# Three blocks of 16 rows instead of four in the stacks of q and k

### Which function is being tuned?

```python
q = (x @ Wq.T + bq).reshape(b, s, h, dh) * cos(rot)
k = (x @ Wk.T + bk).reshape(b, s, h, dh) * sin(rot)
scores = einsum('bshd,bthd->bhst', q, k) / sqrt(dh) * spiral_weight
attn = softmax(scores, axis=-1)
out = einsum('bhst,bthd->bshd', attn, v)
```

### Which lines change?

The two lists say at which rows hi and lo of q, and of k, are put. hi·hi, hi·lo and lo·hi remain, lo·lo is dropped. Rows 48 to 63, which no load fills any more, are filled once with zeros, by two transfers that copy rows 64 to 79 after VectorE's memset has zeroed those. SyncE issues them in the step in which the loads of element 0 go out, behind these, and waits for both memsets first. The first `scores1` waits for them.

```diff
-STACK_AT = (((0, 32), (16, 48)), ((0, 16), (32, 48)))
+STACK_AT = (((0, 16), (32,)), ((0, 32), (16,)))
+STACK_PARTS = 3
...
-        STACK_LOADS = 16 * 2 * 4
+        STACK_LOADS = 16 * 2 * STACK_PARTS
...
                         sp.dma_start(tokens(x1_dram, n4), x1[:]).then_inc(s["x1_stored"], 16)
+                if m.n == 1:
+                    unused = slice(DH * STACK_PARTS, 4 * DH)
+                    sp.wait_ge(s["rest_zero"], 2)
+                    for st in (q_st, k_st):
+                        sp.dma_start(st[unused].bitcast(F32), st[4 * DH:5 * DH].bitcast(F32)).then_inc(s["rest_zero"], 16)
                 if n0 and n0.n + 1 < B:
...
                 if h % 8 == 0:
-                    ge(pe, s["rest_zero"], 2)
+                    ge(pe, s["rest_zero"], 2 + 2 * 16)
                     pe.wait_ge(stacked[n.p][h // 8], (n.pair + 1) * STACK_LOADS)
```

### What did one profiled run look like?

How to read it: one execution, slowest core, us unless ns; L and a number is a source line. 1 busy time by engine, 2 the same in 40 slices (tenths; PEclk the granted TensorE clock), 3 DMA queues, 4 the chain that set the end, 5 groups by cost and what they waited for, 6 DMA issues and landing times. The chain is left out here.

```text
span 1115.2 us, 24642 instructions
## 1 busy us (share of the span) xinstructions
PE 894.7 (80%) x7421; PEld 821.9 (74%) x7421; DVE 859.5 (77%) x2278; ACT 642.8 (58%) x1377; POOL 660.2 (59%) x874
## 2 busy tenths in 40 slices
PE   5379999999999999884007777999999999566662
PEld 5368888888888888774006677999999999565662
DVE  4756888888888888875026888999889899368887
ACT  3246777777777777562115666777777777422220
POOL 4222246666666666667702767777777777534544
PEclk9589999999999999995558999999999999687887
DMA  5797889989999999733259985666666664388884
GB/s 142 86 105 109 125 138 182 180 180 180 181 181 182 182 182 171 173 112 121 102 185 309 303 266 172 195 198 192 184 188 185 180 189 115 114 291 295 300 284 173
DMA packets 149011, 204.40 MB, mean 183 GB/s; under 512 B 19875, under 2 KB 125581, under 8 KB 148880
## 3 DMA queue, kind: packets, MB, share of 16 engines
q1 hardware_dynamic: 123120, 147.47, 56.4%
q0 software_dynamic: 21408, 51.18, 15.4%
q10 hardware_dynamic: 4352, 4.20, 1.1%
HBM read 96.52 MB, written 80.80 MB: 159 GB/s over the span
## 5 line engine op out<-in xcount | busy, mean ns | idle before, releaser
L1156 POOL DMA_INDIRECT yk_scratch<-y_sb,iw x254 | 270.4, 1064 | 127.8 <-ACT y_sb L1214 53.4
L1414 PE MATMUL ps_gu<-x_hi,gu_s 128*96 128x256 f32 x1272 | 276.9, 303 | 49.2 <-DVE act L1395 39.9
L1414 PEld LDWEIGHTS ps_gu<-x_hi,gu_s 128*96 128x96 f32 x1272 | 197.7, 174 | 52.2 <-issue 38.6
L309 POOL DMA_INDIRECT xs_scratch<-rows,slot_u x192 | 193.0, 1005 | 59.5 <-issue 54.5
L613 DVE TENSOR_REDUCE mx<-ps 128x2 f32<-128x512 f32 x256 | 174.9, 685 | 55.9 <-PE ps L861 53.4
L462 ACT ACTIVATE pt<-ps 128x512 f32<-128x512 f32 x256 | 153.0, 608 | 85.6 <-PE ps L875 79.7
L1414 PE MATMUL ps_gu<-x_lo,gu_s 128*96 128x256 f32 x636 | 186.7, 294 | 0.0
L873 PE MATMUL ps<-q_st,k_st 128*128 128x256 f32 x512 | 139.0, 294 | 5.8 <-ACT pt L462 5.0
L875 PE MATMUL ps<-nmx,sel 128*128 128x256 f32 x512 | 132.5, 281 | 0.0
L861 PE MATMUL ps<-k_st,q_st 128*128 128x256 f32 x512 | 114.9, 306 | 17.6 <-DVE k_st L772 14.2
L1414 PE MATMUL ps_y<-wd_s,a_hi 96*128 96x256 f32 x636 | 123.2, 287 | 7.0 <-DVE a_lo L1398 5.1
(11 more groups left out here) (199 smaller groups left out, 2073.5 us busy)
## 6 DMA issues: line engine op xcount, KB each, us to landing
xin<-xs_scratch SPq DMA_DIRECT2D x127, 264.0 KB
wres<-yk_scratch SPq DMA_DIRECT2D x16, 1536.0 KB, 6.8
wres<-in_wall SPq DMA_DIRECT2D x7, 1280.0 KB, 6.8
xs_scratch<-padt SPq DMA_DIRECT2D x33, 264.0 KB, 4.1
q_st<-qk_hi SPq DMA_DIRECT2D x64, 128.0 KB
k_st<-qk_hi SPq DMA_DIRECT2D x64, 128.0 KB
q_st<-qk_lo SPq DMA_DIRECT2D x64, 128.0 KB
k_st<-qk_lo SPq DMA_DIRECT2D x64, 128.0 KB
```

The source lines that it names most:

```text
L309: g.indirect_dma_start(out=xs_dram, out_offset=bass.IndirectOffsetOnAxis(ap=slot_u[:, n.p, j, k:k + 1], axis=0), in_=rows[:, n.p, j, k], i ...
L1156: g.indirect_dma_start(out=yk_dram, out_offset=bass.IndirectOffsetOnAxis(ap=iw[:, c % IB, i, 0:1], axis=0), in_=y_sb[:, c % YB, i], in_off ...
L1414: ins = t.matmul(out, a, b, start=start and i == 0, stop=stop and i == len(terms) - 1)
```

### How long did it take before?

| what | before |
|---|---|
| time, median of 3 runs | 1112.26 us (1110.6 to 1114.92) |
| profiled execution: its time, its span | 1116.9 us, 1115.2 us |
| TensorE busy | 894.7 us (80%) |
| VectorE busy | 859.5 us (77%) |
| ScalarE busy | 642.8 us (58%) |
| GpSimd busy | 660.2 us (59%) |
| transfers of 1,536 KB, `wres<-yk_scratch`, x16 | median 6.8 us from issue to landing |
| transfers into `q_st` and `k_st` | 256, of 128 KB each |

### What was expected?

The prediction took TensorE to bound the steady part, leaving the opening to decide. It summed 1112.3 + 8.5 (zeroing transfers) - 4.2 (ScalarE's vanished wait) = 1116.5 us, range 1110.5 to 1121.

### Did it help?

Change in run time: +0.73%.

| | before | changed |
|---|---|---|
| time, median of 12 runs each | 1113.2 us (1110.6 to 1117.85) | 1122.49 us (1119.42 to 1125.35) |
| ratio, 95% interval | 1 | 1.0073 (1.0058 to 1.0088), about 8.1 us slower |
| profiled execution: its time, its span | 1116.9 us, 1115.2 us | 1121.16 us, 1119.2 us |

The steady part first: busy time by stretch of the changed kernel (columns as in rows 1).

What follows compares the result with a forecast made beforehand.

Steps and rivals of the forecast that it cites:

- The steady part gains nothing: Attention, some 14 of 16 elements: TensorE busy 29.15 of 30 us, so a quarter fewer transfers bring next to nothing.
- The transfers come on top: Opening: element 0's loads have landed, first scores wait for the second memset, and the two new transfers start behind it.
- The zeroing costs 8.5 us: Opening, before the first scores: the two zeroing transfers, with their issues, add 8.5 us to the path.
- Two bounds: Opening, zeroing data: 9.4 us at 112 GB/s or 4.5 us at the 1,536 KB transfers' pace, plus two 0.60 us issues.
- The first bound: Opening: zeroing at the stack loads' 112 GB/s, 9.4 us of data, 10.6 us with the two issues.
- 4.2 us come back: ScalarE's evacuation for element 2: its 4.23 us wait for element 1's last load goes, giving 4.2 us back.
- The way to a slower result that was named: Zeroing at stack-load pace, 10.6 us, and TensorE finding another wait, nothing back: 1123 us; chance of slower 0.37.
- The forecast of no change: Whole kernel: 1116.5 us, no change by the half-per-cent bound, though on the slow side; chance 0.56.
- the mis-sized term: Opening path: the 8.5 us added for the two zeroing transfers.

### Why was the prediction wrong?

The main cause of the outcome: the two transfers that zero rows 48 to 63 stand between VectorE's second memset and the first scores, and while they run no engine works (0 us busy from 45 to 55 us). In the changed kernel the first scores start 12.60 us after that memset, before they started 0.06 us after it. These transfers alone, added to the kernel before with its 16 loads a step, made it 0.98% slower (0.68 to 1.28), 10.9 us. The smaller loads alone, with rows 48 to 63 filled under the memsets by stale data in place of zeros, made it 0.32% faster (0.15 to 0.49), 3.6 us. The whole change measured 0.73% (0.58 to 0.88), 8.1 us.

- **The steady part gains nothing: right.** The transfers' share fell from 0.92 to 0.73 in the same stretch, and TensorE stayed busy for 29.1 of 30 us, at a granted clock of 1.00 before and after. The delay that the change leaves early in attention, 7.9 us, is 8.1 us at the last element.
- **The transfers come on top, since the loads of element 0 have landed before the memset ends: right.** In the changed kernel the transfers move 0 GB/s from 35 to 40 us, and the first scores are released by the second zeroing transfer.
- **The zeroing costs 8.5 us: this is the step that failed.** It measured 12.5 us. Two bounds stood in the sum, 10.6 us by the pace of the stack loads and 5.7 us by that of a load from HBM over 128 partitions, and a value between them was taken without a reason for the middle. The first bound was the right neighbour: the stack loads, too, copy from SBUF to SBUF and write to 16 partitions. The landings of the zeroing transfers lie 5.1 us apart, 102 GB/s for 524,288 bytes. Even that bound was 1.9 us short. With one of the two transfers moved under the memset, 7.66 us passed to the first scores in place of 12.60: one transfer takes 4.94 us, two take 9.9 us (the bound had 9.4), and 2.7 us are left for the start of the first and the landing of the last (the bound had two issues, 1.2 us).
- **The pace goes by the partitions.** The same bytes over 64 partitions landed 7.2 us after the issue where 16 partitions took 12.1 us. The length of a row did not set it: rows of 32 KB went at 102 GB/s, pieces of 1 KB, in the stack loads, at 111 and 112 GB/s. The Trainium skill (SBUF — State Buffer, section "Door 1: The DMA port swizzle") says that bits of the partition number pick one of 16 ports, and has 104 GB/s measured for 1 MiB on partitions 0 to 15, which are four ports; by its formula rows 48 to 63 lie on four ports too, and rows 64 to 127 on eight. The traces agree in kind: 102 GB/s between the two landings on 16 partitions, and 178 GB/s, 1.7 times that, on 64; that ports are what binds here is not shown by a run of its own. Of the penalty for small descriptors the Trainium skill (DMA: Bandwidth & Descriptors, section "Why small descriptors are slow (HBM only)") says that "SBUF↔SBUF transfers don't suffer this penalty". The rates of the 1 KB and the 32 KB pieces agree with it.
- **4.2 us come back by ScalarE's vanished wait for the loads of element 1: near in size, by two ways in place of one.** The wait is gone in the changed kernel and with the smaller loads alone, and still there, 4.1 us, where only the zeroing was added. One step after it the zeroing alone leaves 11.9 us of delay, the whole change 7.9 us: 4.0 us come back. Alone, the smaller loads gained 3.5 us at that place of the trace, and 3.6 us (1.7 to 5.5) in the time. But the evacuation itself started only 2.3 us sooner, as a wait of 2.28 us for TensorE took the place of the other. The remaining 1.2 us go with TensorE's clock: before, TensorE is busy for 2.02 of 5 us behind that wait and is then granted 0.50 of its clock for 3 us; with the smaller loads alone the clock stays at 1.00. The step from this evacuation to the next took 26.2 us before and 26.1 us with the zeroing alone, where the clock fell, and 25.0 us in the four other kernels, where it stayed, one of them with a wait of 3.6 us for the loads. No run changed the clock alone.
- **The way to a slower result that was named** took 10.6 us for the zeroing and nothing given back, 1123 us. That the time came near it, 1122.49 us, is luck: the loads gave their part back, and the zeroing cost more than its upper bound.
- **The forecast of no change** rested on the mis-sized term: with 12.5 in place of 8.5 us the sum is 1113.2 + 12.5 - 4.2 = 1121.5 us, 0.75% slower, 1 us from what was measured. The first number is the kernel before over 12 runs; the sum had started from 1112.3 us, the median of three, and this alone took 0.9 us from it.

Zeroing each stack behind its own memset put one of the two transfers under the other memset: the first scores then start 7.66 us after it, and the kernel is 0.28% (0.08 to 0.49) slower than before in place of 0.73% (0.58 to 0.88).

### What carries over to other kernels?

Work done once can outweigh work saved in every step, when the step is bound elsewhere and the one-time work stands on an opening path where nothing runs beside it: here 10.9 us against 3.6 us. Price a transfer by the row nearest to it in source, destination and number of partitions, not by its bytes and another transfer's rate; when two bounds differ by a factor of two, ask which of them shares the limit. A dependent chain of memset, transfer and first use also pays for start and landing, 2.7 us here beside the 9.9 us of data; begin each link as soon as its own input is ready.

### What was not expected?

SyncE's issue of the next load (`xs<-in_x`) took 4.25 us behind the two zeroing transfers, where it took 0.60 us before, and 2.13 us behind the same bytes over 64 partitions; the one after it (`xs_scratch<-padt`) took 4.76 us in place of 0.39 us. With only one narrow transfer in front, when each stack is zeroed behind its own memset, `xs<-in_x` took 0.58 us again and the issue after it 4.26 us. The lines of that last run:

```profile
45.94 0.54 SPq L245 DMA_DIRECT2D k_st<-k_st  x1
46.52 0.58 SPq L249 DMA_DIRECT2D xs<-in_x  x1
47.15 4.26 SPq L218 DMA_DIRECT2D xs_scratch<-padt  x1
```

So SyncE's issues stretched while these transfers were under way, each time from the third issue on, counted from the first transfer that was under way. It cost nothing that shows here: from 40 to 110 us no engine of the changed kernel waits for a transfer other than the second zeroing one. What holds the issue back was not tried.
